# Heads of a perceiver block: maxima by pairs, another group shifted, and the first inverse sums moved to GpSimd and PE

**Profiler page.** How to read it: one execution, slowest core, us unless ns; L and a number is a source line. 1 busy time by engine, 2 the same in 40 slices (tenths; PEclk the granted TensorE clock), 3 DMA queues, 4 the chain that set the end, 5 groups by cost and what they waited for, 6 DMA issues and landing times.

```text
span 103.0 us, 2267 instructions
## 1 busy us (share of the span) xinstructions
PE 98.2 (95%) x744; PEld 86.6 (84%) x744; DVE 76.3 (74%) x217; ACT 72.6 (71%) x268; POOL 65.1 (63%) x47
## 2 busy tenths in 40 slices
PE   5999999999999999999999999999999999997990
PEld 1489999999999999999999999999998984965660
DVE  0412959949999999998777887777979645699641
ACT  4019599499999999998778877789779505489410
POOL 6405499859999999999866886667968004204020
PEclk9999999999999999999999999999999999999999
DMA  2999999999999999999999999996000000000001
GB/s 68 320 412 419 409 412 411 403 407 407 407 406 412 404 411 407 409 409 407 401 414 411 404 410 405 396 370 205 2 0 6 0 0 0 0 0 0 6 0 51
DMA packets 8746, 27.86 MB, mean 271 GB/s; under 512 B 1120, under 2 KB 1824, under 8 KB 8736
## 3 DMA queue, kind: packets, MB, share of 16 engines
q1 hardware_dynamic: 8736, 27.73, 68.8%
HBM read 27.59 MB, written 0.13 MB: 269 GB/s over the span
## 4 chain that ended last, share of the span: by engine, by line
PE 91%; ACT 4%; DVE 1%; issue 0%
PE bank L330 43%; PE bank L342 21%; PE bank L345 10%; PE bank L361 3%; ACT head_exp L612 3%; PE bank L472 1%; PE bank L351 1%; PE bank L366 1%; PE bank L416 1%; PE bank L533 1%; PE bank L517 1%; PE bank L397 1%; PE bank L422 1%; PE bank L491 1%; PE bank L354 1%; DVE head_max L756 1%
## 5 line engine op out<-in xcount | busy, mean ns | idle before, releaser
L289 POOL TENSOR_TENSOR rows_split<-rows_ring,rows_split 128x1024 fp32r<-128x1024 f32 (+1 forms) x25 | 58.4, 2335 | 16.8 <-ACT rows_split L551 16.7
L330 PE MATMUL bank<-query_t,cols_ring 128*128 128x128 f32 x392 | 47.4, 275 | 0.1
L330 PEld LDWEIGHTS bank<-query_t,cols_ring 128*128 128x128 f32 x392 | 45.6, 192 | 1.3 <-ACT query_t L542 0.4
L562 ACT ACTIVATE bank<-bank,neg_max 128x128 f32<-128x128 f32 x98 | 32.9, 336 | 7.2 <-DVE neg_max L691 7.0
L342 PE MATMUL bank<-rows_split,probs 128*128 128x512 f32 x92 | 34.7, 412 | 0.0
L551 ACT CAST rows_split<-rows_ring 128x1024 fp32r<-128x1024 f32 (+1 forms) x25 | 25.8, 1033 | 6.3 <-DMA rows_ring<-ctx_rows_dram 5.2
L708 DVE SCALAR_TENSOR_TENSOR probs<-bank,inv_sums,probs 128x128 fp32r<-128x128 f32 x98 | 27.6, 345 | 0.9
L345 PE MATMUL bank<-rows_split,probs 128*128 128x256 f32 x92 | 25.6, 278 | 0.0
L691 DVE TENSOR_REDUCE neg_max<-bank 128x4 f32<-128x512 f32 (+1 forms) x25 | 16.8, 672 | 8.3 <-PE bank L330 8.3
L342 PEld LDWEIGHTS bank<-rows_split,probs 128*128 128x128 f32 x92 | 17.3, 189 | 3.0
L562 ACT ACTIVATION_READ_ACCUMULATOR bank<-bank,neg_max 128x1 f32 x98 | 19.7, 201 | 0.0
(11 more groups left out here) (99 smaller groups left out, 64.2 us busy)
## 6 DMA issues: line engine op xcount, KB each, us to landing
cols_ring<-ctx_cols_dram SPq DMA_DIRECT2D x24, 512.0 KB, 15.0
rows_ring<-ctx_rows_dram SPq DMA_DIRECT2D x24, 512.0 KB, 15.2
wqk_sb<-w_qk_dram SPq DMA_DIRECT2D x1, 512.0 KB, 11.9
cols_ring<-ctx_cols_dram SPq DMA_DIRECT2D x1, 256.0 KB, 11.7
rows_ring<-ctx_rows_dram SPq DMA_DIRECT2D x1, 256.0 KB, 12.5
wv_sb<-w_v_dram SPq DMA_DIRECT2D x1, 256.0 KB, 11.5
wproj_sb<-w_proj_dram SPq DMA_DIRECT2D x1, 256.0 KB, 10.2
wffn_sb<-w_ffn_dram SPq DMA_DIRECT2D x1, 256.0 KB, 9.5
```

The source lines that it names most:

```text
L289: pool.tensor_tensor(rows_split[:, b, 0:n, 1, :], rows_ring[:, slot * STEP:slot * STEP + n, :], rows_split[:, b, 0:n, 0, :].bitcast(F32), ...
L330: last = pe.matmul(into[:, t * P:(t + 1) * P], cols_ring[:, slot * STEP + t, c, :], query_t[:, c, :], start=(c == 0), stop=(c == DC - 1))
L562: last = act.activation(on[:, t * P:(t + 1) * P], on[:, t * P:(t + 1) * P], ACT.Exp, bias=neg_max[:, b, t:t + 1], accum_out=sums[:, b, t:t ...
```

**Starting point.**

- time, median of 3 runs: 105.24 us (105.09 to 105.32)
- the profiled execution: its own time, from first to last instruction (span): 103.0 us
- granted clock of TensorE, as a share of full speed: 1.000
- PE busy: 98.2 us, 95%
- VectorE (DVE) busy: 76.3 us, 74%
- ScalarE (ACT) busy: 72.6 us, 71%
- GpSimd (POOL) busy: 65.1 us, 63%

**Task.**

```python
x = x + xattn(ctx_1024, layernorm(x))      # x 1x128x256, ctx 1x12544x256
x = x + attn(layernorm(x))
x = x + ffn(layernorm(x))

# attn, the part that the change touches (T = 128, C = 256, H = 16, hd = 16)
qkv = einsum('btc,cd->btd', x, w_attn) + b_attn
q, k, v = heads(q), heads(k), heads(v)
att = einsum('bhqd,bhkd->bhqk', q, k) * (1.0 / sqrt(hd))
att = where(causal, att, -inf)
att = softmax(att, axis=-1)
y = einsum('bhqk,bhkd->bhqd', att, v)
out = einsum('btc,cd->btd', y, w_proj) + b_proj
```

**Patch.** Five things are changed in the stage of the heads. The maxima of the first group are taken in two instructions of 256 columns, and ScalarE starts on the first two heads after the first of them. The group that is shifted ahead of its exponentials, and folded on GpSimd, is the third instead of the second. The inverse sums of the first eight heads, which ScalarE now adds up itself, are inverted on VectorE as soon as groups one and two are done; GpSimd spreads them over columns (VectorE did), PE turns them right behind the third group, and ScalarE copies them back (VectorE did) ahead of its copy of the third group. On PE the two turnings of the last group come ahead of the first and of the second weighing, instead of behind them. The PSUM banks of the two turned inverses are exchanged.

```diff
@@ -135,7 +135,7 @@
         v_ps = bank[7]
         exp_t_ps = [bank[0], bank[2], bank[5]]
         exp_t_ends = [bank[0], bank[2]]
-        inv_ps = [bank[7][:, 0:P], bank[4][:, 0:P]]
+        inv_ps = [bank[4][:, 0:P], bank[7][:, 0:P]]
         y_t_ps = [bank[1], bank[3]]
         x2_ps, x2_t_ps, ffn_ps = bank[6][:, 0:D], [bank[3][:, P:2 * P], bank[1][:, P:2 * P]], bank[0]
 
@@ -187,6 +187,7 @@
         exp_t_copied = [sem(f"exp_t_copied{j}") for j in range(GROUPS)]
         exp_t_copied_end = sem("exp_t_copied_end")
         y_summed = sem("y_summed")
+        first_inv_ready = sem("first_inv_ready")
         head_inv_ready = sem("head_inv_ready")
         inv_spread = sem("inv_spread")
         inv_copied = sem("inv_copied")
@@ -297,8 +298,11 @@
             pool.tensor_tensor(wffn_sb[:].rearrange("p c o -> p (c o)"), wffn_sb[:].rearrange("p c o -> p (c o)"),
                                low_rank[:], ALU.add).then_inc(wffn_ready, 1)
 
-            pool.wait_ge(head_exp_ready, 2)
-            pool.tensor_tensor(folded[:], head_exp[:, 1, :, 0:P // 2], head_exp[:, 1, :, P // 2:P], ALU.add)\
+            pool.wait_ge(first_inv_ready, 1)
+            pool.tensor_copy(head_inv_wide[:, 0], head_inv[:, 0].rearrange("p e m -> p m e").unsqueeze(3)
+                             .to_broadcast([P, HM, 2, HD])).then_inc(head_inv_ready, 1)
+            pool.wait_ge(head_exp_ready, 3)
+            pool.tensor_tensor(folded[:], head_exp[:, 2, :, 0:P // 2], head_exp[:, 2, :, P // 2:P], ALU.add)\
                 .then_inc(fold_step, 1)
             pool.wait_ge(fold_step, 1)
             pool.tensor_tensor(folded[:, :, 0:P // 4], folded[:, :, 0:P // 4], folded[:, :, P // 4:P // 2], ALU.add)\
@@ -498,12 +502,12 @@
             turn_x1(0)
             turn_x1(1)
             turn_exps(2)
+            spread_inverse(0)
+            turn_end(0)
             pe.wait_ge(v_copied, 2)
             weigh_values(0)
-            turn_end(0)
+            turn_end(1)
             weigh_values(1)
-            turn_end(1)
-            spread_inverse(0)
             spread_inverse(1)
             weigh_values(2)
             weigh_values(3)
@@ -604,8 +608,10 @@
 
             def exps_by_head(j):
 
-                act.wait_ge(head_max_ready, j + 1)
+                act.wait_ge(head_max_ready, j + 2 if j else 1)
                 for m in range(HM):
+                    if j == 0 and m == 2:
+                        act.wait_ge(head_max_ready, 2)
                     if j == GROUPS - 1 and m == 2:
                         act.wait_ge(v_copied, 2)
                     e = m % 2
@@ -626,9 +632,11 @@
                    .then_inc(exp_t_copied[j], 1)
 
             exps_by_head(0)
-            exps_shifted(1)
-            exps_by_head(2)
+            exps_by_head(1)
+            exps_shifted(2)
             exps_by_head(3)
+            act.wait_ge(inv_spread, 1)
+            act.copy(inv_t[:, 0, :], inv_ps[0]).then_inc(inv_copied, 1)
             copy_exp_t(2)
             act.wait_ge(exp_turned, GROUPS + 1)
             act.copy(head_exp_t[:, GROUPS - 1, 2:HM].rearrange("p m q -> p (m q)"), exp_t_ends[1][:, 0:2 * P])\
@@ -756,7 +764,8 @@
                 dve.tensor_reduce(head_max[:, j, :].rearrange("p (i e) -> p i e", e=2), by_head(head_scores[j]), AX_X, ALU.max, negate=True)\
                    .then_inc(head_max_ready, 1)
 
-            def invert_sums(c):
+            def invert_second_sums():
+                c = DC - 1
                 link(dve.reciprocal(head_inv[:, c], head_sums[:, c]))
                 dve.tensor_copy(head_inv_wide[:, c], head_inv[:, c].rearrange("p e m -> p m e").unsqueeze(3)
                                 .to_broadcast([P, HM, 2, HD])).then_inc(head_inv_ready, 1)
@@ -765,14 +774,20 @@
                 dve.wait_ge(y_summed, 2 * c + 2)
                 dve.tensor_tensor(y_t[:, c, :], y_t_ps[c][:, 0:P], inv_t[:, c, :], ALU.mult).then_inc(y_t_ready, 1)
 
-            maximum_of_heads(0)
+            dve.wait_ge(head_scores_ready, 1)
+            for i in range(2):
+                dve.tensor_reduce(head_max[:, 0, 2 * i:2 * i + 2],
+                                  head_scores[0][:, i].rearrange("p (e k) -> p e k", k=P), AX_X, ALU.max, negate=True)\
+                   .then_inc(head_max_ready, 1)
             maximum_of_heads(1)
-            dve.wait_ge(head_max_ready, 2)
-            dve.tensor_tensor(shifted[:].rearrange("p (i e) k -> p i e k", e=2), by_head(head_scores[1]),
-                              head_max[:, 1, :].rearrange("p (i e) -> p i e", e=2).unsqueeze(3)
+            maximum_of_heads(2)
+            dve.wait_ge(head_max_ready, 4)
+            dve.tensor_tensor(shifted[:].rearrange("p (i e) k -> p i e k", e=2), by_head(head_scores[2]),
+                              head_max[:, 2, :].rearrange("p (i e) -> p i e", e=2).unsqueeze(3)
                               .to_broadcast([P, 2, 2, P]), ALU.add).then_inc(shifted_ready, 1)
-            maximum_of_heads(2)
             maximum_of_heads(3)
+            dve.wait_ge(head_exp_ready, 2)
+            dve.reciprocal(head_inv[:, 0], head_sums[:, 0]).then_inc(first_inv_ready, 1)
             dve.wait_ge(v_ready, 1)
             dve.wait_ge(pads_ready, 1)
             v_view = v_ps[:, 0:D].rearrange("p (c e m d) -> p c e m d", c=DC, e=2, d=HD)
@@ -783,17 +798,13 @@
             copy_exp_t(0)
             copy_exp_t(1)
 
-            dve.wait_ge(head_exp_ready, 1)
             dve.wait_ge(fold_step, 2)
-            link(dve.tensor_reduce(head_sums[:, 0, 1, :], folded[:, :, 0:P // 4], AX_X, ALU.add))
-            invert_sums(0)
+            link(dve.tensor_reduce(head_sums[:, 1, 0, :], folded[:, :, 0:P // 4], AX_X, ALU.add))
             dve.wait_ge(head_exp_ready, GROUPS)
-            invert_sums(1)
+            invert_second_sums()
             dve.wait_ge(exp_turned, GROUPS)
             dve.tensor_copy(head_exp_t[:, GROUPS - 1, 0:2].rearrange("p m q -> p (m q)"), exp_t_ends[0][:, 0:2 * P])\
                .then_inc(exp_t_copied[GROUPS - 1], 1)
-            dve.wait_ge(inv_spread, 1)
-            dve.tensor_copy(inv_t[:, 0, :], inv_ps[0]).then_inc(inv_copied, 1)
             dve.wait_ge(inv_copied, 1)
             finish_y(0)
             dve.wait_ge(inv_copied_end, 1)
```

**Estimate beforehand.** After the weighing loop a chain through ScalarE and PE, no engine busy throughout, sets the end. ScalarE's 0.28 us earlier start moves the weighing's end from 97.08 to near 96.88, 0.20 us gained: 105.05 us, range 104.75 to 105.45.

**Effect.** New time over old: 0.996, so close to no change.

| | before | after |
|---|---|---|
| time, median | 105.34 us (105.07 to 105.71) | 104.90 us (104.46 to 105.39) |
| ratio, 95% interval | | 0.996 (0.9941 to 0.9979) |
| span of the profiled execution | 103.0 us | 103.0 us (its time: 104.79 us) |

A forecast was written before the change was run, and what follows sets the result against it.

The forecast's parts named there:

- the mechanism that was predicted: Stage of the heads: ScalarE starts earlier, PE follows without a gap, weighing ends near 96.88, 0.20 us gained.
- ScalarE starts 0.28 us earlier: First maximum by pairs: ScalarE starts after 256 columns instead of 512, about 0.42 us instead of 0.70.
- the price taken from another 256-column instruction: First maxima on VectorE: about 0.42 us for 256 columns, taken from the 256-column copy.
- PE starts the third turning near 93.8 and runs on without a gap as before: PE after second group and two x1 turns: third turning near 93.8, weighing ends near 96.88, 0.20 us gained.
- The folds leave nothing to spare: Third group's folds, 0.73 + 0.46 us, end near 95.2; second inverses near 96.0, just when PE wants them.
- GpSimd's copy with its broadcast: GpSimd's new copy of the first inverses, put at 0.46 us by the 128-column fold.
- The way to a slower kernel, a copy of 1.27 us: GpSimd's broadcast copy takes 1.27 us: second inverses near 96.8, weighing ends near 97.7, about 105.85 us; chance of slower 0.22.
- the time that was given for them: Second inverses on VectorE: sums, reciprocal and spread take about 0.8 us after the folds, to 96.0.
- ScalarE's added copy: ScalarE ahead of the third group's copy: 0.27 us more, fitting the gain narrowly.

The follow-up runs named there:

- second comparison: The whole change, unaltered, timed again against the kernel before on the same chip as the other experiments: ratio 0.994 (0.9918 to 0.9963).

**Why the prediction was right, and by which steps it was not.**

The prediction was 105.05 us, a little faster; the measured median is 104.90 us against 105.34 (ratio 0.996, 0.9941 to 0.9979), and the ratio was 0.994 (0.9918 to 0.9963) in a second comparison. That the time came so near is in part luck. A gain of 0.20 us was predicted, and 0.44 us were measured between the medians, 0.63 in the second comparison. The gain has two parts. In the second comparison, with both kernels on one chip (29 and 6 executions), the mean span fell from 103.20 to 102.85 us and the mean time outside of the span (an execution's time less its own span) from 2.05 to 1.76 us. The mean spans are rough, since single ones lie between 102.7 and 103.7 us; by the traces the stage of the heads is 0.24 us shorter. This first part is the mechanism that was predicted, at nearly its size. The second, 0.29 us, was in no step.

**What makes the span shorter.** The main cause is ScalarE's earlier start on the exponentials, kept by the other parts of the change. From the first head score to the end of the last weighing the stage took 7.97 us before and 7.73 us after, 0.24 us less where 0.20 was predicted. The end of the third group's turning on PE divides it in two (us):

| what was changed | to the end of the third turning | from there to the end of the weighing | stage |
|---|---|---|---|
| nothing | 5.55 | 2.42 | 7.97 |
| first maxima by pairs alone | 5.61 | 2.43 | 8.04 |
| all but the pairs | 5.68 | 2.31 | 7.99 |
| pairs, and the third group shifted | 5.41 | 2.43 | 7.84 |
| everything | 5.41 | 2.32 | 7.73 |

With everything changed except the pairs the stage gained nothing. With the pairs alone it gained nothing either: ScalarE starts 0.26 us earlier, finishes the first group and then waits for VectorE, which has the subtraction for the second group behind a split reduce that costs it 0.07 us. With the pairs and the shifted group in third place the first part is 0.14 us shorter. The early inverses and PE's new order do nothing for the first part and shorten the second by 0.11 us, with or without the pairs.

**ScalarE starts 0.28 us earlier.** Right: 0.26 us, 1.15 instead of 1.41 us after the first head score. The reduce of 256 columns gave its result after 0.43 us, as the price taken from another 256-column instruction, 0.42 us, had it.

**PE starts the third turning near 93.8 and runs on without a gap as before.** The order of events was right; the size of both halves was not, and the errors nearly cancelled. The third turning was to come 0.20 us earlier, and its end came 0.14 us earlier, 5.41 instead of 5.55 us after the first head score. ScalarE had the third group ready when it was predicted: at 93.99 us, which is 93.68 on the clock of the kernel before, whose first head score came 0.31 us earlier, against 93.70. But PE was still at the second group's four tiles and the x1 turns, which it had done in the kernel before while it waited for the third group. The prediction had them done near 93.8; they took 0.66 us, begun from idle, and 0.22 us, and were done at 94.40 - 0.31 = 94.09. The third turning followed at once and was shorter by its start from idle, 0.44 us in the chain instead of 0.66, which won part of this back. And the stretch behind the third turning, taken as work without a gap, was not all work. In the kernel before, the sixteen weight loads of the last two weighings came in two runs with 0.22 us between them, a wait for ScalarE's copy of the last two heads, though the chain of waits showed 0.76 us of PE there without a break. After the change the same sixteen loads come in one run and the weighing takes 0.57 us; part of that goes to a new wait for the second inverses, and 0.10 us are left.

A chain whose pieces on one engine touch is therefore not proof that the engine never waited. Each of these matmuls stands in the profile with about 0.27 us, more than the pause of 0.22 us between the loads, so the matmul rows cover it. The ends of matmuls in the profile are modelled. The Trainium skill, on its page "Perfetto Trace Analysis", section "Summary: the profiler window per engine type", likewise lists the end of TensorE's window as an estimated one.

**The folds leave nothing to spare.** Right in kind, with a smaller price. GpSimd's copy with its broadcast took 0.29 us, not 0.46, and was over as the third group's exponentials came. The way to a slower kernel, a copy of 1.27 us, did not come about. The second inverses came 0.16 us before the time that was given for them, counted on the clock of the kernel before (96.15 - 0.31 = 95.84 us against 96.0), and PE still waited for them: its weight load for the second turning of inverses stood idle for 0.20 us until VectorE's spread, and this turning stands in the chain with 0.26 us, the first with 0.11. ScalarE's added copy took 0.33 us where 0.27 was predicted, and its copy of the third group still ended 0.11 us earlier than before, 6.60 instead of 6.71 us after the first head score.

**What the early inverses bring to the stage.** The prediction gave them no gain of their own. With the pairs and the third group shifted, but the first inverses left on VectorE and PE's order as before, the second inverses came equally early, 6.73 us after the first head score, since VectorE has time while GpSimd folds. The 0.11 us that this kernel lacks against the full change go with the old wait in the last weighing: ScalarE's last copy starts 6.90 us after the first head score instead of 6.58, as PE turns the last heads behind the weighings there. How much of it is due to PE's order and how much to the moved inverses was not tried.

**What lies outside of the span.** No step of the prediction looked there; it held that the gain in the stage is the gain in the time. In the kernels that hold GpSimd's new copy, time less span was 1.75 to 1.77 us on average; in the kernel before and in the kernels with the pairs alone or with pairs and shift 2.04 to 2.08 us. The new semaphore is not the reason: declared and unused in the kernel before it left 2.06 us, and the change without it had 1.75 us. One more GpSimd copy in the kernel before, into a tile that nothing reads, lowered it to 1.86 us with the span unchanged (103.38 us in both); one more ScalarE copy left 2.10 us, and moving a copy from VectorE to ScalarE left 2.06 us. So 0.21 of the 0.29 us go with an instruction more on GpSimd, if it does in the changed kernel what it did in the kernel before. Why the time outside of the span is shorter with it stays open, as does what makes up the last 0.08 us.

**What to carry to other kernels.**

An earlier first result is worth only what the next producer can follow. Here the faster start of ScalarE was lost to one subtraction on VectorE until another group took that place. Before an engine is called gapless, look at its queue of weight loads or at the instruction that feeds it, since a wait of 0.22 us lay in a chain that looked unbroken. Where a group stands behind idle time in one chain and behind work in the other, compare the ends and not the starts: the third turning's start read from the chains was 0.09 us later, its end 0.14 us earlier. And for gains under 0.5%, compare span with span and time less span with time less span: one instruction on an idle engine moved the second by 0.2 us here.

**What was not expected of the hardware.**

Time less span isn't one constant. Over the timed executions it was 2.06 us (1.97 to 2.13) for the kernel before and 1.77 us (1.69 to 1.84) for the changed one, and an added GpSimd copy of 0.29 us alone gave 1.86 us (1.77 to 1.92). The Trainium skill, on its page "Runtime: NRT & Kernel Launch", section "The launch sequence", calls the gap between a profile's total and the reported time invariant over kernels, with a range of 6.02 to 6.67 us over 14 of them. That is another difference than the one taken here, and 0.29 us would fit into its range, so the two do not contradict each other. What the runs here show is that the difference between the time and the profile's span moved by 0.29 us between two nearly equal programs, with no overlap of single executions.
